# Eight-layer gated cross-attention: a third probability buffer in the wide attention, a moved feed-forward product, eight filler matmuls as each heads stage begins

### What does this kernel compute?

```
x += tanh(gx0) * attention0(norm(x), ctx)          # 16 heads of 8, key mask
x += tanh(gf0) * tanh(norm(x) @ W @ A1 @ A2 + b)
x += tanh(gx1) * single_head_attention(norm(x), ctx)
x += tanh(gf1) * (attention1 inside, 16 heads of 8, then a mixture of 8 experts, top 2)
x += tanh(gx2) * wide(norm(x), ctx)                # 16 heads of 64, one shared key and value,
                                                   # out = softmax(q k + mask) v Wout + (silu(gate) * val) W2
x += tanh(gf2) * (rotary attention, 16 heads of 8, causal, then 8 experts, top 2)
x += tanh(gx3) * attention3(norm(x), ctx)          # 16 heads of 8, row mask and causal
x += tanh(gf3) * (nearest of 8 centroids picks one expert)
```

### What was edited?

- `wprobs(k)` gives three probability buffers for the wide stage: the two halves of `probs` and the first half of `un`. Unit k uses buffer k % 3 and maximum `mx[:, k % 3]`. `added(k)` waits for `transposes(k - 3)` instead of `transposes(k - 2)`.
- VectorE's `hidden(0)` moves from the last step of k = 6 to the second step of k = 7, behind `shifted(7)`. `hidden(1)` stays where it is. TensorE's and ScalarE's parts of both keep their places.
- In each heads stage, in the step after the scores and values of unit 0, TensorE emits eight filler matmuls into `TP`. Where there is no rotation it first waits for the second `q_taken`, ScalarE's copy of the keys out of `TP` (L565), a count that was skipped before.

```diff
+FILL = 8
...
-                self.mx = sb(name("mx"), [P, 2, 8])
+                self.mx = sb(name("mx"), [P, 3, 8])
...
+            def wprobs(self, k):
+                return (self.probs[:, 0, :], self.probs[:, 1, :], self.un[:, 0:PT])[k % 3]
...
-        def keep_warm(s, times):
+        def keep_warm(s, times, bank=None):
             for _ in range(times):
-                nc.tensor.matmul(s.OY[:, 16 * VCOLS:], warm_w[:, :], warm_x[:, :], start=True, stop=True,
+                nc.tensor.matmul((bank or s.OY)[:, 16 * VCOLS:], warm_w[:, :], warm_x[:, :], start=True, stop=True,
                                  skip_group_check=True)
...
                     if rope is None:
                         pe.wait_ge(*c.next("q_taken"))
-                        c.skip("q_taken")
...
                 if k == 0 and rope is None:
                     values(OY)
                 yield
+                if k == 0:
+                    if rope is None:
+                        pe.wait_ge(*c.next("q_taken"))
+                    keep_warm(s, FILL, TP)
                 if k >= 1:
                     transposes(k - 1)
...
                 dve.wait_ge(*c.next("big_scores"))
-                if k >= 2:
+                if k >= 3:
                     dve.wait_ge(*c.next("big_probsT"))
...
                 if k in (8, 9):
                     hidden(2 * k - 14)
+                if k == 7:
+                    hidden(0)
                 yield
                 if 1 <= k < 9:
                     normed(k - 1)
                 yield
-                if k in (6, 7):
-                    hidden(k - 6)
+                if k == 7:
+                    hidden(1)
...
-            c.skip("big_probsT", 2)
+            c.skip("big_probsT", 3)
```

More of the change, by code:

```diff
@@ L862, in transposes @@
                 for b in range(BT):
-                    mm = pe.transpose(TP[:, b * P:(b + 1) * P], s.probs[:, k % 2, b * P:(b + 1) * P], C("ident"))
+                    mm = pe.transpose(TP[:, b * P:(b + 1) * P], s.wprobs(k)[:, b * P:(b + 1) * P], C("ident"))
                 mm.then_inc(*c.give("big_probsT"))
@@ L971, in wide_act @@
                     a.wait_ge(*c.next("big_shifted"))
-                    a.activation(s.probs[:, k % 2, :], s.probs[:, k % 2, :], ACT.Exp).then_inc(*c.give("big_exped"))
+                    a.activation(s.wprobs(k), s.wprobs(k), ACT.Exp).then_inc(*c.give("big_exped"))
                 if k == 2 and p < 2:
@@ L1014, in added @@
                 addmask = masks[:, 2 * p + k // 2 % 2, :]
-                p4 = s.probs[:, k % 2, :].rearrange("p (b m k) -> p b m k", b=BT, m=2)
+                p4 = s.wprobs(k).rearrange("p (b m k) -> p b m k", b=BT, m=2)
                 dve.wait_ge(*c.next("big_scores"))
-                if k >= 2:
+                if k >= 3:
                     dve.wait_ge(*c.next("big_probsT"))
@@ L1022, in added @@
                 dve.wait_ge(*c.next("big_added"))
-                p3 = s.probs[:, k % 2, :].rearrange("p (a k) -> p a k", k=SEQ)
-                link(c, dve.tensor_reduce(s.mx[:, k % 2, :], p3, AX.X, ALU.max))
+                p3 = s.wprobs(k).rearrange("p (a k) -> p a k", k=SEQ)
+                link(c, dve.tensor_reduce(s.mx[:, k % 3, :], p3, AX.X, ALU.max))
             def shifted(k):
-                p3 = s.probs[:, k % 2, :].rearrange("p (a k) -> p a k", k=SEQ)
-                dve.tensor_tensor(p3, p3, s.mx[:, k % 2, :].unsqueeze(2).to_broadcast([P, 8, SEQ]), ALU.subtract)\
+                p3 = s.wprobs(k).rearrange("p (a k) -> p a k", k=SEQ)
+                dve.tensor_tensor(p3, p3, s.mx[:, k % 3, :].unsqueeze(2).to_broadcast([P, 8, SEQ]), ALU.subtract)\
                    .then_inc(*c.give("big_shifted"))
@@ L1041, in normed @@
             def normed(k):
-                p3 = s.probs[:, k % 2, :].rearrange("p (a k) -> p a k", k=SEQ)
-                s8 = s.mx[:, k % 2, :]
+                p3 = s.wprobs(k).rearrange("p (a k) -> p a k", k=SEQ)
+                s8 = s.mx[:, k % 3, :]
                 dve.wait_ge(*c.next("big_exped"))
@@ L1129, in wide_pool @@
                 if 1 <= k < 9:
-                    p3 = s.probs[:, (k - 1) % 2, :].rearrange("p (a k) -> p a k", k=SEQ)
+                    p3 = s.wprobs(k - 1).rearrange("p (a k) -> p a k", k=SEQ)
                     g.wait_ge(*c.next("big_inverse"))
-                    g.tensor_tensor(p3, p3, s.mx[:, (k - 1) % 2, :].unsqueeze(2).to_broadcast([P, 8, SEQ]), ALU.mult)\
+                    g.tensor_tensor(p3, p3, s.mx[:, (k - 1) % 3, :].unsqueeze(2).to_broadcast([P, 8, SEQ]), ALU.mult)\
                      .then_inc(*c.give("big_probs_normed"))
```

### What did one profiled run look like?

How to read it: one execution, slowest core, us unless ns; L and a number is a source line. 1 busy time by engine, 2 the same in 40 slices (tenths; PEclk the granted TensorE clock), 3 DMA queues, 4 the chain that set the end, 5 groups by cost and what they waited for, 6 DMA issues and landing times. The chain is left out here.

```text
span 1377.0 us, 23880 instructions
## 1 busy us (share of the span) xinstructions
PE 1157.4 (84%) x9146; PEld 828.6 (60%) x9146; DVE 607.4 (44%) x1412; ACT 498.0 (36%) x1182; POOL 367.6 (27%) x328
## 2 busy tenths in 40 slices
PE   5988978888679699789897879898796899888784
PEld 4666755656457576775565666465575656756553
DVE  3544555355433236562554773454231344434322
ACT  2433523344234353341242442143342433234242
POOL 2022041330411404411312231404215170431422
PEclk9997978899889899689697999898798966779797
DMA  9000000000412110000000000400122310000122
GB/s 342 10 1 1 2 4 13 5 15 14 145 53 59 52 36 14 14 1 1 1 2 7 7 8 6 159 2 27 55 58 56 119 34 2 2 30 1 37 75 65
DMA packets 54029, 52.87 MB, mean 38 GB/s; under 512 B 6816, under 2 KB 49312, under 8 KB 53024
## 3 DMA queue, kind: packets, MB, share of 16 engines
q1 hardware_dynamic: 48800, 40.85, 9.2%
q0 software_dynamic: 5120, 10.50, 2.6%
HBM read 34.02 MB, written 17.30 MB: 37 GB/s over the span
## 5 line engine op out<-in xcount | busy, mean ns | idle before, releaser
L374 POOL TENSOR_TENSOR small<-small,neghalf 128x4 f32<-128x4 f32 x56 | 56.9, 1025 | 526.5 <-DVE small L396 315.9
L1583 PEld LDWEIGHTS bank<-wmoe,otx 128*128 128x128 f32 x764 | 108.3, 201 | 100.9 <-issue 90.5
L661 DVE TENSOR_REDUCE mx<-bank 128x8 f32<-128x512 f32 x128 | 88.0, 688 | 150.7 <-PE bank L493 134.8
L1583 PE MATMUL bank<-wmoe,otx 128*128 x764 | 112.9, 288 | 47.3 <-DVE otx L1690 15.5
L1275 POOL DMA_INDIRECT yg<-ybuf,posi x80 | 76.6, 958 | 266.7 <-DMA ybuf<-otx 239.9
L578 ACT ACTIVATE probsT<-bank 128x512 f32<-128x512 f32 x128 | 73.1, 597 | 165.6 <-PE bank L505 159.5
L516 PEld LDWEIGHTS bank<-vblk,probsT 128*64 128x64 f32 x2048 | 80.7, 156 | 40.9 <-ACT probsT L578 22.0
L516 PE MATMUL bank<-vblk,probsT 128*64 128x18 f32 x2048 | 92.6, 227 | 12.9 <-ACT probsT L578 11.0
L505 PE MATMUL bank<-csb,probs 128*128 128x128 f32 x512 | 92.4, 321 | 8.9 <-ACT probs L582 8.2
L299 PE MATMUL bank<-warm_x,warm_w 128*128 128x224 bf16 x540 | 98.4, 287 | 0.0
L1249 POOL DMA_INDIRECT xbuf<-rows,posi x80 | 80.3, 1004 | 66.0 <-DVE ebi L1236 34.7
(11 more groups left out here) (279 smaller groups left out, 2075.5 us busy)
## 6 DMA issues: line engine op xcount, KB each, us to landing
ybuf<-otx SPq DMA_DIRECT2D x122, 64.0 KB
xblk<-xbuf SPq DMA_DIRECT2D x26, 256.0 KB
wmoe<-in_w_moe SPq DMA_DIRECT2D x3, 2048.0 KB
wmoe<-in_w_moe SPq DMA_DIRECT2D x1, 3072.0 KB
xbuf<-otx SPq DMA_DIRECT2D x2, 1472.0 KB, 19.9
wmoe<-in_w_moe SPq DMA_DIRECT2D x1, 1536.0 KB
xbuf<-rows,posi POOLq DMA_INDIRECT x80
yg<-ybuf,posi POOLq DMA_INDIRECT x80
```

Of the source, the lines that this page charges most:

```text
L661: link(c, dve.tensor_reduce(s.mx[:, k % 2, :], s3, AX.X, ALU.max))
L1583: mm = pe.matmul(YB[:, 0:P], aT[:, na % 3, ch * P:(ch + 1) * P], wmoe[:, bass.ds(e * (H * P) + at, P)], start=(ch == 0), stop=(ch == H - 1))
```

### What were the times without the change?

| | |
|---|---|
| median of 3 runs | 1390.13 us (1376.54, 1390.13, 1393.41) |
| the profiled execution, its own time | 1378.8 us |
| its span, first to last instruction | 1377.0 us |
| mean granted clock of TensorE | 0.861 |
| TensorE busy | 1157.4 us, 84% |
| VectorE busy | 607.4 us, 44% |
| ScalarE busy | 498.0 us, 36% |
| GpSimd busy | 367.6 us, 27% |
| filler matmuls (L299) | 540 |

### Did it help?

The edit saved 3.1% of the run time.

The changed kernel takes 1336.7 us (median of four: 1335.3 to 1338.0) against 1383.3 for the kernel before (four: 1374.6 to 1393.4). The ratio is 0.969, 95% interval 0.964 to 0.974. The forecast was 1341. The profiled execution took 1335.3 us, its span is 1333.5 against 1377.0, and the mean clock is 0.89 against 0.861.

What follows compares the result with a forecast made beforehand. Heads stages follow TensorE's clock; in the wide stage VectorE waits for TensorE's transposes. 15 + 7 + 23.4 - 3.5 = 41.9 us off 1378.8 gives 1337, plus 4 for a quick profiled run: 1341, range 1318 to 1368.

Steps and rivals of the forecast that it cites:

- rival against idle time as the cause: Heads stages: their own thin matmuls (18 to 64 columns) lower the clock, fillers win nothing; 1364 us, chance 0.17.
- rival of TensorE taking VectorE's place: Wide stage: clock stays at half level, TensorE needs 20.1 us for two units; gain 4 instead of 22, 1359, chance 0.13.
- the two built on it: Both preceding rivals together, 1382 us, chance 0.07; or TensorE bounding the wide stage's second round too, 1415, chance 0.05.
- 15 us were forecast for the first round and 7 for the second: Wide stage: gain from buffer and moved product, ends 4 and 20.4 us first round, 0 and 7.6 second.
- one of the two score units at the half level: Wide stage, first round: one unit's scores and weighing grow from 6.1 to 11.5 us, a loss of 5.4.
- What is won is the idle time: Moved product, wide stage: VectorE's idle time ahead of hidden(0) is saved, 2.0 us first round, 3.0 second.
- 23.4 us were forecast for three stages: First-round heads stages attention1, rotary and attention3: fillers gain 1.3 + 5.4 + 16.7 us; ends 0 and 32.5.
- I give the other three what the first has, 7.1 us of half level: Heads stages but the first: half level costs 3.1 us each, so attention1 takes 32.0 us, the other two 35.5.
- each within 32 to 37 us: Sign of being right: four first-round heads stages in this range, clock near 0.90, under 0.7 us idle ahead of first transposes.
- For the second round I count nothing: Second-round heads stages: no gain from fillers was put into the sum.
- 3.5 us were charged: Fillers' cost, charged in the rotary stage: 0.9 us first round, 1.7 + 0.9 second; ends 0 and 18.
- The rule of under 1%: Skill rule against the forecast: all fillers together could win at most 13.8 us, with the sum near 1351.

Runs made afterwards that it cites:

- thin fillers: Changed kernel with twenty, then thirty-five, filler matmuls of 16 columns per stream instead of eight of 224: 1356.8 and 1374.2 us, ratios 0.980 and 0.994.
- rank fillers: Changed kernel with attention3's eight gathers spread one at a time, plus twenty fillers ahead of each of three rank products: 1331.7 us, ratio 0.959.

### Why was the prediction right, point by point?

**What bounds the kernel.** It held: heads stages follow TensorE's clock, the wide stage VectorE and its wait for a buffer. The rivals fall in what they forecast. The rival against idle time as the cause said that fillers win nothing: with wide fillers attention0 takes 32.4 us and attention1 28.7, in thirteen of fourteen places in seven profiles; without, 35.5 to 40.0 and 33.3 to 35.0, in ten of ten. That shows that wide fillers in this place hold the clock, but not that idle time is what lets it fall: 1.36 us of it did no harm in the rotary stage, and thin fillers held the rotary stage in neither run. The rival's own reason, thin work, so stays open. The rival of TensorE taking VectorE's place, and with it the two built on it, said that the wide stage would stay at the half level: the clock of the stretches shown is 1.00 in both rounds.

**Third buffer and moved product.** 15 us were forecast for the first round and 7 for the second; 17.9 and 7.7 came in the changed kernel, 90.4 to 72.5 and 88.9 to 81.1. The mis-sized term is "one of the two score units at the half level", -5.4 us: there was none. Part of that went into two things that I had at nothing: a wait of VectorE, 1.52 us at 555.23, for scores of TensorE whose semaphore came 3.2 us behind their rows (551.97 to 555.20) with gathers in flight, and VectorE's two subtractions at 563.81, which took 2.65 us instead of 1.29 while GpSimd scaled expert rows from 562.33 to 565.90. The split was wrong in a way the sum hides: the buffer was worth 15.8 and 6.2 us by itself against 13 and 4.6, the move 0.9 and 0.4 against 2 and 3. "What is won is the idle time" fails wherever VectorE has a longer wait ahead, here for a buffer, that takes the time back.

**Heads clock.** 23.4 us were forecast for three stages and 23.9 came from four, by two errors that cancel. The step "I give the other three what the first has, 7.1 us of half level" was too careful, and the first stage gained too: with fillers most stages have none at all. And attention3, forecast at 35.5, took 44.5: it met a pause beside the gathers that the kernel before had not. Without the gathers the fillers' worth there is 40.0 - 32.4 = 7.6 us in one pair of runs. So two of the four stages miss the sign "each within 32 to 37 us", attention1 on the good side. "For the second round I count nothing" was wrong for the rotary stage: with all three edits its second round took 33.6 to 33.8 us in five of five profiles with eight wide fillers, and 37.3 to 41.1 in the nine others (37.6 before, 38.3 with four fillers).

**The sum.** It came out near by luck as well. The parts that were forecast to gain 45.4 us gained 53.1, the rotary stage's second round included, and 9.6 came back in stretches that the prediction leaves out.

**Fillers' cost.** 3.5 us were charged. Ahead of the first transposes of attention0 nothing was lost (0.34 us idle is left); in the rotary stage they begin 2.67 us after the scores, with four fillers 2.24, so eight cost some 0.4 us of the 0.9 charged. With fillers alone the stretch with both second rounds of wide and rotary took 233.07 us against 233.12. The waits for the second `q_taken` don't show.

**The rule of under 1%.** The Trainium skill's page "TensorE: Matmul & The Clock Gate" puts the whole cost of warming up, in its part on the clock gate, under 1% of a typical span. Fillers alone gave 1.1% (0.4 to 1.9), which doesn't contradict it; the changed kernel against the one without fillers, 0.969 to 0.987, is 1.9%.

**The spread.** I added 4 us as the profiled run of before was a quick one. Of the changed kernel it lies 1.4 below the median, and four runs span 2.7 us where four of before span 18.8: with most first-round stages held at the full level, less may be left to chance. But the fillers don't do that in every run: the runs with fillers only and with rank fillers span 20 us each.

### What carries over to other kernels?

Ask for the granted clock stage by stage before costing anything on TensorE, and try wide idle matmuls in the waits at the start of a stage of thin ones. In the first round four did here what eight did, in the rotary stage's second round they didn't, and thin ones were worse in total. A third buffer pays where the wait for the second one is the last to end, and a moved product only once that wait is gone. A stage that gets faster meets other traffic: look at which transfers will then lie beside it, and try to spread gathers that run in a row. When an engine stands still, ask which semaphore it waits for and who raises it: the engine with the longest idle row need not be the one that is held up.

### What did the runs show that I had not expected?

Gathers in a row on GpSimd went with a pause of 7.6 to 8.4 us in five profiles (it ends 0.3 to 1.1 us after the last gather on the time line), ahead of a copy of ScalarE that waits 0.69 us where no gathers run, and of 3.4 us, two copies later, where they began later; one at a time they did no such harm. What came late was TensorE's word that its transposes were done. What TensorE lacks there isn't shown. The Trainium skill's page "Runtime: NRT & Kernel Launch", under "Instruction fetch mechanics", says that each engine fetches its program through a DMA queue, mostly hidden. A fetch held up behind the gathers doesn't fit the trace: in none of the five does a packet of the instruction queues lie in the last 7 us of the pause. Nor is it settled why four kernels had the same eight gathers in a row and no such pause: the kernel before, the moved product alone, the third buffer alone and thirty-five thin fillers, in which TensorE's longest idle time beside them is 1.2 us. In all four the stage was at the half level during most of the gathers, in the five at the full level until the pause.
